# A second FFN block between the LayerNorm and K, attention clusters 11 slots apart, K and V stores from ACT's queue

**Profiler page.** How to read it: one execution, slowest core, us unless ns; L and a number is a source line. 1 busy time by engine, 2 the same in 40 slices (tenths; PEclk the granted TensorE clock), 3 DMA queues, 4 the chain that set the end, 5 groups by cost and what they waited for, 6 DMA issues and landing times.

```text
span 2070.6 us, 38852 instructions; the slowest of 8 cores (2044.0 to 2070.6 us)
## 1 busy us (share of the span) xinstructions
PE 1924.0 (93%) x13696; PEld 887.1 (43%) x13696; DVE 967.5 (47%) x1366; ACT 454.7 (22%) x498; POOL 613.0 (30%) x583
## 2 busy tenths in 40 slices
PE   0899969999897999999999999999999999999996
PEld 0565424344343444444444444444444443444442
DVE  3677322132342102221466567666666665656541
ACT  1556100000010110000233333333333332323320
POOL 1111100000000000000343445554654564565654
PEclk9899978889998999999999999999999999999998
DMA  5666873947889333421344355545555555455444
GB/s 168 214 212 207 173 209 118 197 128 167 232 272 267 113 102 118 144 78 56 103 130 143 116 149 161 151 131 176 161 152 161 158 151 173 137 164 176 147 145 153
DMA packets 192237, 326.66 MB, mean 158 GB/s; under 512 B 75954, under 2 KB 103986, under 8 KB 180658
## 3 DMA queue, kind: packets, MB, share of 16 engines
q1 hardware_dynamic: 146400, 280.84, 44.1%
q0 software_dynamic: 5264, 29.64, 7.2%
q10 hardware_dynamic: 40386, 13.69, 2.8%
HBM read 253.33 MB, written 87.82 MB: 165 GB/s over the span
## 4 chain that ended last, share of the span: by engine, by line
PE 82%; DMA 10%; DVE 4%; issue 1%; POOL 1%; ACT 1%; SPq 0%; POOLq 0%; ACTq 0%; DVEq 0%
PE pd L674 34%; PE ps L616 21%; PE ps L638 8%; PE ps L596 5%; PE ps L699 4%; PE pa L744 3%; DMA vd<-stg 2%; PE ps L724 2%; DMA kd<-stg 2%; PE ps L583 2%; DMA out<-fy 1%; DMA rawl<-qt 1%; DMA wraw<-wq 1%; PE pd L533 1%; DVE mx L930 1%
## 5 line engine op out<-in xcount | busy, mean ns | idle before, releaser
L674 PE MATMUL pd<-ffw,xnT 128*128 128x512 fp8e4 x3584 | 845.6, 383 | 0.4 <-DVE tt L955 0.4
L616 PE MATMUL ps<-ring,xnT 128*128 128x512 bf16 x2048 | 474.4, 398 | 21.0 <-DVE stg L798 20.0
L674 PEld LDWEIGHTS pd<-ffw,xnT 128*128 128x128 bf16 x3584 | 319.6, 98 | 362.8 <-issue 13.4
L930 DVE TENSOR_REDUCE mx<-ps 128x8 bf16<-128x1024 f32 x256 | 312.9, 1222 | 216.6 <-PE ps L699 215.2
L1040 ACT ACTIVATE et<-ps 128x1024 bf16<-128x1024 f32 x256 | 262.1, 1024 | 683.4 <-PE ps L724 683.4
L616 PEld LDWEIGHTS ps<-ring,xnT 128*128 128x128 bf16 x2048 | 207.5, 101 | 287.4 <-issue 120.2
L638 PE MATMUL ps<-xnT,ring 128*128 128x512 bf16 x1024 | 225.7, 383 | 26.7 <-ACT stg L1027 15.5
L798 DVE TENSOR_TENSOR stg<-ps,bias 128x512 bf16<-128x512 f32 x64 | 44.0, 691 | 379.2 <-PE ps L616 339.6
L1152 POOL TENSOR_TENSOR qbd<-qst,mask 128x512 bf16<-128x512 bf16 x128 | 134.6, 1052 | 276.1 <-PE ps L724 275.7
L1152 POOL TENSOR_TENSOR kbd<-kst,mask 128x512 bf16<-128x512 bf16 x128 | 140.5, 1097 | 113.9 <-PE ps L699 106.5
L1160 POOL TENSOR_TENSOR xr<-xr,tt 128x512 f32<-128x512 f32 x112 | 145.0, 1295 | 86.6 <-DVE tt L955 85.9
(11 more groups left out here) (64 smaller groups left out, 1226.6 us busy)
## 6 DMA issues: line engine op xcount, KB each, us to landing
wraw<-wq SPq DMA_DIRECT2D x64, 1024.0 KB, 7.2
xt<-xin SPq DMA_DIRECT2D x64, 512.0 KB, 6.3
raw<-qt SPq DMA_DIRECT2D x56, 512.0 KB, 4.8
xr<-xin SPq DMA_DIRECT2D x112, 256.0 KB, 3.5
out<-xr SPq DMA_DIRECT2D x112, 256.0 KB, 2.7
fy<-out SPq DMA_DIRECT2D x75, 256.0 KB, 3.7
out<-fy SPq DMA_DIRECT2D x75, 256.0 KB, 3.7
od<-avs ACTq DMA_DIRECT2D x512, 18.0 KB
```

What stands on the lines that cost most here:

```text
L616: ins = e.matmul(ps[:, mm * 512:(mm + 1) * 512], xnT[:, k, m * 128:(m + 1) * 128], ring[:, (oo + 4) % 6 * 8 + kk, :], start=(k == 0), stop ...
L674: ins = e.matmul(pd[u % 3][:, :], xnT[:, k, m * 128:(m + 1) * 128], ffw[:, hb % 3, c % 4, q * 512:(q + 1) * 512].bitcast(FP8), start=(c == ...
L930: e.reduce_max(dst, ps[:, hh * 1024:(hh + 1) * 1024].rearrange("p (j i e) -> p j i e", j=2, i=4), axis=AX.X).then_inc(s_mx, 1)
```

**Timings so far.**

| what | before |
|---|---|
| time, median of 3 runs | 2062.49 us (2061.92 to 2077.55) |
| profiled execution, its own time | 2072.12 us |
| its span on the slowest core (7) | 2070.6 us |
| spans of the cores 0 to 7 | 2045.0, 2054.5, 2052.8, 2044.0, 2047.0, 2055.1, 2069.6, 2070.6 us |
| granted TensorE clock of the cores 0 to 7 | 0.975, 0.974, 0.979, 0.979, 0.980, 0.977, 0.966, 0.962 |
| busy, core 7: PE, DVE, POOL, ACT | 1924.0 (93%), 967.5 (47%), 613.0 (30%), 454.7 us (22%) |
| bytes moved by core 7's DMA | 326.66 MB, mean 158 GB/s |

**Reference program.**

```python
# x: (1, 16384, 4096)
xn = layernorm(x)
# attention: per token, among its heads (d: 128, h: 32 query heads, 8 key/value heads)
q = einsum('bse,edh->bsdh', xn, Wq) + bq
k = repeat(einsum('bse,edh->bsdh', xn, Wk) + bk, 4, axis=-1)
v = repeat(einsum('bse,edh->bsdh', xn, Wv) + bv, 4, axis=-1)
scores = einsum('bsdh,bseh->bsde', q, k) / sqrt(128)
attn = einsum('bsde,bseh->bsdh', softmax(scores, -1), v).reshape(1, 16384, 4096)
# FFN: 4-bit weights, two in a byte, stored as int32
W = (high and low nibbles of qweight) * scales + zeros          # (4096, 4096)
ffn = einsum('bsi,oi->bso', xn, W) + 2.0 * ((xn @ lora_A.T) @ lora_B.T)
out = x + attn + ffn
```

**Change tried.** The second FFN block (16 units) is taken out of the slot schedule and run between the LayerNorm stage and K, as the first block's units are (unit_0). Its quantized weights are loaded and split by VectorE in the last rounds of the LayerNorm stage, its columns of x are loaded again from DRAM, and its outputs stored, from ACT's queue. The sums over Wq begin beside it: 14 of the 64 pieces, one after each unit's eviction from the third on; the rest follow in K (three before every four evictions, as before) and V, and none is left for Q. The slot schedule has six blocks (3072 slots); clusters come every 11 slots, the turn of the row maximum at slot 7 of a cluster, the splits of FFN weights at slot 8. K's and Q's stores move from SP's queue to ACT's, and V is stored to DRAM in whole rows of 512 elements, and read back accordingly. At the start the first x tile is loaded ahead of the quantized weights, for which there are four buffers, two before. The turn of the row maximum is a matmul with the identity, a transpose before, and the low-rank matmul of the first two blocks has 128 rows, 17 before, the rest zeros. The clearing of semaphores at the start is spread over five engines. SBUF addresses of the last stage move so that the areas fit.

```diff
-DENSE = (NU - MT) * KT
+FU = 2 * MT
+DENSE = (NU - FU) * KT
 S0 = 40
-HP = 13
-AT_MT = 8
-AT_LONG = 10
+HP = 11
+AT_MT = 7
+AT_LONG = 8
...
 def unit_end(u):
-    return 32 * (u - MT + 1) + (28 if u % MT == MT - 2 else 0)
+    return 32 * (u - FU + 1) + (28 if u % MT == MT - 2 else 0)
 
 
...
 def dequant_slot(n):
     nb, c = divmod(n, 8)
-    b = 512 * (nb - 2)
+    b = 512 * (nb - 3)
     if c < 4:
         return phased(b + 60 + 100 * c, AT_LONG)
     return phased(b + 457, AT_LONG) + HP * (c - 4)
...
             for m in range(MT):
+                if m == 1:
+
+                    e.wait_ge(s_x[0][3], 16)
...
-            e.wait_ge(s_xn, 2 * MT)
-            e.wait_ge(s_cp, MT)
+            e.wait_ge(s_dq, 8)
             e.wait_ge(s_tp, 4 * MT)
-            e.dma_start(out=bqraw, in_=bqin.to_broadcast([128, 4096])).then_inc(s_bq, 16)
+            e.dma_start(out=scl1, in_=scin[:, 512:1024].to_broadcast([128, 512])
+                        ).then_inc(s_scl, 16)
             e.dma_start(out=bkraw, in_=bkin.to_broadcast([128, 1024])).then_inc(s_bk, 16)
             y_store(14)
+            y_store(15)
+            e.wait_ge(s_dq, 16)
+            e.dma_start(out=bqraw, in_=bqin.to_broadcast([128, 4096])).then_inc(s_bq, 16)
             e.wait_ge(s_bias, 4)
             wq_load(0)
             wq_load(1)
-            y_store(15)
-            i = 0
-            for mg in range(8):
-                for _ in range(3):
-                    wq_next(i)
-                    i += 1
-                for n in range(4 * mg, 4 * mg + 4):
-                    kq_store(n)
-            while i < 52:
+            for i in range(64):
                 wq_next(i)
-                i += 1
-            for mg in range(4):
-                for _ in range(3):
-                    wq_next(i)
-                    i += 1
-                for n in range(64 + 4 * mg, 68 + 4 * mg):
-                    kq_store(n)
             e.wait_ge(s_ws, 64)
-            for n in range(8, 10):
+            for n in range(16, 18):
                 raw_load(n)
             e.wait_ge(s_wst[0], 16 * 16)
...
-                e.dma_start(out=vt[:, m % 2, 0:8, :],
-                            in_=vd[m * 128:(m + 1) * 128, :].rearrange("p (h t) -> p h t", h=8)
-                            ).then_inc(s_v[m % 2], 16)
+
+                rows = vd.rearrange("(b t c p) n -> b t p c n", b=2, t=4, c=4)
+                for b in range(2):
+                    e.dma_start(out=vt[:, m % 2, 4 * b:4 * b + 4, :],
+                                in_=rows[b, m // 4][:, :, m % 4 * 128:(m % 4 + 1) * 128]
+                                ).then_inc(s_v[m % 2], 16)
...
-                e.matmul(bank0(u), l1b[:, u * 128:(u + 1) * 128], bzl,
+                e.wait_ge(s_l1e, min(u + 1, MT))
+                nb, m = divmod(u, MT)
+                if m == 0:
+                    e.wait_ge(s_bzl, 32 * (nb + 1))
+                e.matmul(bank0(u), l1b[:, m * 128:(m + 1) * 128], bzl1 if nb else bzl,
                          start=True, stop=True, skip_group_check=True).then_inc(s_l2, 1)
+
+            def unit_0(u):
+                nb, m = divmod(u, MT)
+                if u >= 3:
+                    e.wait_ge(s_t2, u - 2)
+                for c in range(8):
+                    if m == 0:
+                        e.wait_ge(s_dq, 8 * nb + c + 1)
+                    if c == 4 and u >= 1:
+                        low_rank_0(u - 1)
+                    for q in range(4):
+                        k = 2 * c + q % 2 + 16 * (q // 2)
+                        w = (ffw1 if nb else ffw0)[:, c // 4, c % 4, q * 512:(q + 1) * 512]
+                        ins = e.matmul(bank0(u), xnT[:, k, m * 128:(m + 1) * 128],
+                                       w.bitcast(FP8),
+                                       start=(c == 0 and q == 0), stop=(c == 7 and q == 3),
+                                       skip_group_check=True)
+                ins.then_inc(s_main, 1)
 
 
 
                                        xnT[:, k, u * 128:(u + 1) * 128],
                                        start=(k == 0), stop=(k == KT - 1))
                     ins.then_inc(s_l1, 1)
-                    if u >= 3:
-                        e.wait_ge(s_t2, u - 2)
-                    for c in range(8):
-                        if u == 0:
-                            e.wait_ge(s_dq, c + 1)
-                        if c == 4 and u >= 1:
-                            low_rank_0(u - 1)
-                        for q in range(4):
-                            k = 2 * c + q % 2 + 16 * (q // 2)
-                            ins = e.matmul(bank0(u), xnT[:, k, u * 128:(u + 1) * 128],
-                                           ffw0[:, c // 4, c % 4,
-                                                q * 512:(q + 1) * 512].bitcast(FP8),
-                                           start=(c == 0 and q == 0), stop=(c == 7 and q == 3),
-                                           skip_group_check=True)
-                    ins.then_inc(s_main, 1)
+                    unit_0(u)
+
+            for u in range(MT, FU):
+                unit_0(u)
 
...
             def turn_max(H):
+
+
                 hh = H % 2
                 e.wait_ge(s_mx, H + 1)
-                e.transpose(ps[:, hh * 1024:hh * 1024 + 64].bitcast(BF16), mx[:, hh, :],
-                            ident).then_inc(s_mt, 1)
+                e.matmul(ps[:, hh * 1024:hh * 1024 + 128], mx[:, hh, :], ident,
+                         start=True, stop=True, skip_group_check=True).then_inc(s_mt, 1)
...
+            tile_stats(0)
             for n in range(4):
                 split_0(n)
-            tile_stats(0)
+            tile_evict(0)
+            tile_stats(1)
             for n in range(4, 8):
                 split_0(n)
-            for m in range(MT + 2):
-                if 1 <= m <= MT:
+            for m in range(1, MT + 2):
+                if 2 <= m <= MT:
                     tile_evict(m - 1)
                 if m >= 2:
                     scale_0(m - 2)
                     tile_stats(m + 1)
                 if 1 <= m <= MT:
                     lora_evict(m - 1)
+
+                for n in {MT - 1: (8,), MT: (9, 10), MT + 1: (13, 14, 15)}.get(m, ()):
+                    split_0(n)
                 if m >= 2:
                     add_low_0(m - 2)
-            e.wait_ge(s_bk, 16)
...
-            e.wait_ge(s_bias, 4)
+                for n in {MT: (11, 12)}.get(m, ()):
+                    split_0(n)
+
+            def bias_sums():
+                e.wait_ge(s_bk, 16)
...
+                e.wait_ge(s_bias, 4)
+
+            i = 0
+            for u in range(MT, FU):
+                scale_0(u)
+                add_low_0(u)
+                if u == MT:
+                    bias_sums()
+                if u >= MT + 2:
+                    wq_sum1(i)
+                    wq_sum2(i)
+                    i += 1
             e.memset(mx, 0.0).then_inc(s_zero, 1)
             e.wait_ge(s_ta, 2 * MT)
             e.memset(pa[:, :], 0.0).then_inc(s_zero, 1)
             e.wait_ge(s_zero, 2)
-            i = 0
...
-            while i < 52:
+            while i < 64:
                 wq_sum1(i)
                 wq_sum2(i)
                 i += 1
+            for n in range(64, 80):
+                kq_evict(n)
             for mg in range(4):
-                for _ in range(3):
-                    wq_sum1(i)
-                    wq_sum2(i)
-                    i += 1
-                for n in range(64 + 4 * mg, 68 + 4 * mg):
-                    kq_evict(n)
-            for mg in range(4):
-                for n in range(2 * mg + 8, 2 * mg + 10):
+                for n in range(2 * mg + 16, 2 * mg + 18):
                     split(n)
                 for n in range(80 + 4 * mg, 84 + 4 * mg):
                     kq_evict(n)
                 e.wait_ge(s_mt, H + 1)
                 if H >= 2:
                     e.wait_ge(s_B, H - 1)
...
+            def x_load_0(u):
+
+                m = u % MT
+                stored(e, u - 4)
+                e.dma_start(out=xrl[:, u % 4, :], in_=xin[m * 128:(m + 1) * 128, 512:1024]
+                            ).then_inc(s_xl[u % 4], 16)
+
+            x_load_0(MT)
+            x_load_0(MT + 1)
+            for u in range(MT, FU):
+                if u + 2 < FU:
+                    x_load_0(u + 2)
+                e.wait_ge(s_add, u + 1)
+                e.dma_start(out=out_rows(u), in_=xrl[:, u % 4, :]).then_inc(s_yl[u % 4], 16)
+            def kq_store(n):
+
+                blk_i, r = divmod(n, 16)
+                dst, nb = (kd, blk_i) if blk_i < 2 else (qd, blk_i - 4)
+                e.wait_ge(s_kq, n + 1 if blk_i < 2 else n - 31)
+                e.dma_start(out=dst[r * 128:(r + 1) * 128, nb * 512:(nb + 1) * 512],
+                            in_=stg[:, n % 2, :]).then_inc(s_sg[n % 2], 16)
+
+            for n in range(32):
+                kq_store(n)
             e.wait_ge(s_cst, 64)
             for n in range(32, 64):
```

(146 more changed lines are left out.)

92 lines of the change are left out of this document (48 added, 44 removed).

**Forecast.** TensorE was taken to set the time, through its waits and clock. 2062.5 - 38 - 10 - 15 + 6 + 10 = 2015.5 us, leaned down to a forecast of 2000 us, range 1970 to 2035.

**After the run.** Slower: a run takes 1.6% more time than it did.

The changed kernel takes 2098.36 us (median; 2062.49 us before), 1.0157 times the time of before, 95% interval 1.013 to 1.0184. It is slower; 2000 us had been forecast. Every kernel here also has a slower state, in which a die runs at a lower clock (2311.0 us in one execution of the changed kernel); ratios, profiles and times given for one execution are of the faster state.

A forecast was written before the change was run, and what follows sets the result against it.

The forecast's parts named there:

- 10 us on top for longer waits: Attention loop: VectorE's work in a span about 110 us shorter, row maximum with seven slots; its waits may grow, +10 us.
- The way to the other side: Attention loop: all 256 clusters wait some 0.3 us for the row maximum, 77 us, giving about 2083; slower given 0.04.
- Waits for evictions in K and V: LayerNorm to end of V: TensorE waits 46.6 us for evictions; store changes and earlier Wq sums take most, -38 us.
- The new stage: Moved FFN block ahead of K: VectorE waits for Wq pieces between evictions, and x, outputs and Wq share DMA; +6 us.
- The start, -10: Start: first transposes wait 42.9 us; x goes ahead of quantized weights, but the first FFN unit needs all eight; -10 us.
- The clock: After the first stall: 30 us lost to a lower clock, half of it counted back without the stall, -15 us.
- the stretch at 0.81: 165 us after the first stall at clock 0.81: 624 matmuls at 0.264 us against 0.216 later, 30 us lost.
- the first stall: At the start: the first transposes wait 42.9 us of a line's 54.3.
- the sum's 2015.5: Whole kernel: all terms summed to 2015.5 us, then leaned to 2000 because less delayed cores already end near 2045.

**Why the prediction was wrong.**

**The main cause: the loop did not shorten by what moved out of it, because clusters 11 slots apart are too close.** The prediction took the loop to give back all that the new stage costs, and 10 us on top for longer waits. The loop gave back 76.9 of 113.9 us: 37.0 us lost. With the step from 13 to 11 slots alone, in the kernel before (the turn of the row maximum and the splits moved up to fit), the loop grew by 38.0 us (1066.2 to 1104.2) and the kernel took 2096.87 us; with 12 slots it grew by 11. The term was mis-sized by nearly four times. Without these 37.0 us the mean span, which rose by 32.4 us, would have fallen by 4.6: they are what makes the change slower, and the rest is why it had so little to set against them and why even then most of the forecast gain would have been missing. The move itself forces the pitch: behind the 40 slots that lead in, 256 clusters at 12 slots need 3072 more, and the loop has 3072 in all.

It was sized from the wrong number, VectorE's busy share of the loop: 61% before and 62% after, which looks like room. What counts is the room within one cluster. At 3.34 us from cluster to cluster (the median after; 3.77 before) VectorE has a row maximum of 1.22 us and a copy in each, and whatever else falls between two row maxima has to fit behind them. VectorE and GpSimd after, core 3, at one such place, with some rows of TensorE:

```profile
1226.90 0.28 DVE L961 CAST mts<-ps 64x128 bf16<-64x128 f32 x1
1226.98 1.28 POOL L1242 TENSOR_TENSOR xr<-xr,tt 128x512 f32<-128x512 f32 x1 [0.75 <-DVE tt L976]
1227.11 1.71 DVE L844 TENSOR_SCALAR ffw<-raw 128x1024 uint8<-128x1024 uint8 x1
1228.31 1.40 POOL L1234 TENSOR_TENSOR kbd<-kst,mask 128x512 bf16<-128x512 bf16 x1
1228.32 1.69 PE L676 MATMUL pd<-ffw,xnT 128*128 128x512 fp8e4 x7
1228.74 1.52 DVE L846 TENSOR_SCALAR ffw<-raw 128x1024 uint8<-128x1024 uint8 x1
1230.19 1.00 DVE L991 TENSOR_TENSOR og<-ods 128x512 bf16<-128x512 f32 x1
1231.12 1.21 DVE L951 TENSOR_REDUCE mx<-ps 128x8 bf16<-128x1024 f32 x1
...
1232.47 0.22 PE L712 MATMUL ps<-ident,mx 128*128 128x128 bf16 x1 [2.46 <-DVE mx L951]
...
1233.18 0.73 DVE L844 TENSOR_SCALAR ffw<-raw 128x1024 uint8<-128x1024 uint8 x1
...
1234.81 2.69 PE L676 MATMUL pd<-ffw,xnT 128*128 128x512 fp8e4 x7
```

Between two row maxima stand a split of FFN weights in two halves (1.71 and 1.52 us beside GpSimd's work, 0.73 for a half with GpSimd idle, at 1233.18) and a piece of the attention's output (1.00). The next row maximum ends at 1232.33, and TensorE has waited 2.46 us for it. The two halves together take some 1.8 us longer than two of 0.7 us would, an estimate from these rows, and that is most of this wait.

The halves are long because VectorE stands while GpSimd's instruction lasts. In the rows above the first half ends at 1228.82 us, 0.56 us behind the GpSimd instruction that was running when it started (to 1228.26), and the second at 1230.26, 0.55 us behind the next one (to 1229.71). On the eight cores after, 175 halves start while a GpSimd instruction runs; 154 of them end 0.55 to 0.56 us behind its end, whatever was left of it, and have then taken 0.70 to 1.76 us. The 593 others take 0.66 to 0.75. The Trainium skill (SBUF — State Buffer, section "SBUF: two separate sides") calls the SBUF ports that the two engines share an exclusive lock, which the one that starts first holds for its whole instruction, where VectorE runs in a 2-port mode or reads two inputs from SBUF. The trace agrees with these 0.55 us; the mode in which a split runs, no row names. The kernel before has the same (212 of 244 halves), so the change did not bring it, but left less room for it. How much of the loop's 37.0 us it makes up, no run shows.

With the splits of the changed kernel cut to 64 bytes a row, the row maximum's wait fell from 35.2 to 19.1 us in the mean, but the wait for the key diagonal, the keys as GpSimd lays them out for the scores, rose from 12.6 to 20.2, and the loop gained only 11 us. That second wait comes of GpSimd's own late start; GpSimd in the changed kernel, core 3, at one such place:

```profile
1783.81 1.26 POOL L1242 TENSOR_TENSOR xr<-xr,tt 128x512 f32<-128x512 f32 x1 [0.72 <-DVE tt L976]
1788.76 1.07 POOL L1249 TENSOR_TENSOR xr<-xr,ogl 128x512 f32<-128x512 f32 x1 [3.69 <-DMA ogl<-ogd]
1789.79 1.04 POOL L1234 TENSOR_TENSOR kbd<-kst,mask 128x512 bf16<-128x512 bf16 x1
```

It waits 3.69 us for a transfer of the attention's output (ogl), and the key diagonal of the next cluster stands behind that add in its queue. TensorE then waits 3.06 us for that diagonal. Over the run the wait for these transfers is 34.8 us on core 3, 2.0 before, and 30.0 in the kernel before with the schedule alone tightened. This one was issued at 1784.49 us, behind loads of K and Q in SP's queue, and took 4.1 us to land; why they come later at the tighter pitch, no run parts.

The account of core 3, cluster by cluster: starts later than the median pitch come to 42.5 us before (38 clusters) and 77.8 after (90 clusters), so +35.3 of the 40.7 us that this core's loop lost (113.9 less 73.2). TensorE's idle time within the clusters goes from 27.7 to 50.7 us (+23.0). Its time at 1.2 GHz there goes from 23.9 to 34.1 us; half the clock loses half of the difference, 5.1 us. The 7 us that are left are small delays that no recorded wait explains. The clock falls behind long waits: of the ten clusters that start over 2 us late after, eight are followed by such a stretch. TensorE, core 3, ahead of that wait of 2.46 us, behind it, and a cluster later (PEclk is the third number from the end):

```profile
1228.30:1230.00 1.70, 1.70 (x11) 0.60 (x7) 1.70 (x2) 1.45 (x2) 1.40 (x1) 1.00 0.41 154
...
1234.80:1237.30 2.50, 2.50 (x9) 0.93 (x8) 0.98 (x1) 1.02 (x1) 1.04 (x1) 0.58 0.92 358
1239.10:1240.70 1.60, 1.60 (x14) 0.73 (x9) 1.28 (x2) 1.32 (x2) 1.56 (x2) 1.00 0.36 74
```

2.4 GHz ahead of it, a mean of 0.58 behind it, for most of the stretch 1.2 GHz, and 2.4 GHz again. Seven FFN matmuls take 2.69 us there instead of 1.69 (1234.81 and 1228.32 above).

The way to the other side that the prediction named, a wait of 0.3 us at every one of the 256 clusters, had the right place and the wrong form: most clusters keep their pitch, and some 50 more than before are late, ten of them by 2.1 to 5.6 us where seven were over 2 us late before.

**Waits for evictions in K and V, taken as 38 us saved: 15.5.** They fell from 53.0 to 37.5 us in the mean. The prediction put them down to VectorE's sums over Wq pieces ahead of the evictions, to K's stores standing behind Wq transfers in SP's queue, and to V's stores in pieces of 256 bytes. On ACT's queue, K stores at the moments that matter still take nearly as long; one step of the chain of waits, core 7 before and core 3 after:

```profile
508.76 19.30 DMA kd<-stg
```
```profile
486.86 17.92 DMA kd<-stg
```

In the mean the waits in K fell from 25.0 to 19.5 us, and those in V from 28.0 to 18.0, though V's stores left from ACT's queue before, too, and changed only their form; so only 5.5 us of the fall lie where the queue changed. What the queue, the whole rows and the fourteen Wq pieces summed earlier gave each, no run parts. On another queue a store still shares the DMA engines with the Wq transfers. The Trainium skill says so (DMA: Bandwidth & Descriptors, section "Issuing engines are not separate DMA queues"): transfers started by different engines run on the same 16 DMA engines and interleave. The trace agrees with its 17.92 us. With the changed kernel's Wq loads left out, these waits were 3.2 us and the stage of K, V and Q 668.2 us instead of 718.5, so up to 50 us lay in that stream: 37 of them idle time of TensorE, and 12 the lower clock, which went with the waits. Whether the transfers or VectorE's waits for them weigh more, that run does not part.

**The new stage, taken as 6 us over what moves: 19.6.** The prediction looked at Wq pieces between the evictions and at the shared DMA. 14.7 of the 19.6 us are one wait in the mean. VectorE reaches the bias sums behind the first unit, and bq, the bias of Q, has not landed; core 3 after:

```profile
238.92 0.69 DVE L872 TENSOR_TENSOR tl<-ps,tl 128x512 f32<-128x512 f32 x1 [2.91 <-PE ps L561]
239.53 0.68 DVE L901 TENSOR_SCALAR bias<-bkraw 128x1024 bf16<-128x1024 f32 x1
255.32 2.29 DVE L904 TENSOR_TENSOR bqraw<-bqraw 128x2048 f32<-128x2048 f32 x1 [15.11 <-DMA bqraw<-bqin]
```

The kernel before had these sums ahead of K, too, so the wait was to be seen in the change: a transfer that may start only behind the last split, and sums placed only one unit behind it. With the bias sums made two units later in the changed kernel, the stage still took 129.0 us instead of 133.5, because a wait of 6.46 us for the first Wq piece came in their place.

**The start, -10: right, 8.7.** **The clock, taken as 15 us saved: about 5, and not for the reason given.** The prediction took the stretch at 0.81 for a sequel of the first stall. In the kernel before with only the pitch changed, to 11 or to 12 slots, the longest wait of the first transposes is still 43.1 to 45.2 us on every core, and no core has such a stretch; so the stall does not bring it by itself, and what does stays open. Before, it showed on cores 6 and 7 only, whose K, V and Q took 745.0 and 747.5 us where the others took 727.0 to 737.5. Count TensorE's busy time at a lower clock, times the share of the clock that is missing: K, V and Q lost 17.9 us in the mean before (36 to 38 on these two cores, 10 to 13 on the others) and 12.7 after. These 5.2 us, and 13.0 us less idle time, make up the 17.6 that the stage gained, within 0.6; of the 15.5 us saved on evictions, 2.6 went into a new wait for K's weights.

By the measured terms the mean span changes by -8.7 - 17.6 + 19.6 + 37.0 + 2.0 = +32.3 us. The forecast had -10 - 53 + 6 + 10 = -47. Of the 79 us between them, 35 are evictions and clock (53 - 17.6), 27 the loop (37.0 - 10), 14 the new stage (19.6 - 6), and 3 the start and the end. Leaning from the sum's 2015.5 down to 2000 made it worse.

**What to carry to other kernels.**

A busy share of 61% does not say that a pipelined schedule can be drawn tighter: take one period, list what each in-order engine must do in it, also in its worst one, and what its transfers need in microseconds. A block of work that moves costs its full time at the new place at once, but gives it back at the old place only if what is left there can run at the faster pace; draw the old place tighter first, alone, and see what it costs. When a transfer is late, ask what it shares the DMA engines with before its queue is changed.

**What the runs showed of the hardware.**

A half of a weight split on VectorE takes 0.66 to 0.75 us if no GpSimd instruction runs when it starts. If one does, the half ends 0.55 to 0.56 us behind that instruction's end in 154 of 175 cases, so it loses up to about 1 us to it. Behind a wait of 2.46 us TensorE's clock fell to 1.2 GHz, and seven FFN matmuls took 2.69 us instead of 1.69: that wait cost a microsecond more than it shows. Not every such wait is followed by this: of ten clusters over 2 us late on one core, eight were. A K store of 128 KB took 1.7 us in the median and 17.9 us at the longest beside the Wq stream, on ACT's queue as on SP's (19.3).
